# A convolution and attention hybrid on eight cores: the first half centred by the projection's own weights, the gates through DRAM, the key stores on another queue

## The chip, the cores and the metric

The kernel runs on the eight cores of one Trainium2 chip. Every core computes the outputs of its own 128 of 1024 positions for all eight images; the first stages are computed by every core for all positions, so that the cores exchange nothing. The metric is the device time of the slowest core. The engines are PE (TensorE, matmuls), DVE (VectorE), ACT (ScalarE), POOL (GpSimd) and SP (SyncE, which issues most DMAs; POOL issues some). Each has its own queue of instructions, worked off in order; semaphores hold an instruction until others are done.

## The reference

```python
x = L0_conv(x)      # normalized 1x1 convolution to q, k, v; 4 heads over 1024 positions; out_w; + x
t = tokens(x)       # (8 images, 1024 positions, 128 channels)
t = t + L1_attn(ln(t))   # 64 heads of width 2, q and k normalized, causal, @ w_proj.T
t = t + L1_ffn(ln(t))    # ln: mean and variance over the 128 channels
# L1_ffn(x):
feat = mean(x, axis=0)                       # over the 8 images
w = softmax(feat @ Wr + br)                  # (1024 positions, 8 experts)
h = relu(bn(x @ W1 + b1)); h = relu(bn(h @ W2 + b2))     # for each expert
y = h @ Wo + bo
return sum over experts of y * w
```

## The kernel before

The first attention takes the kernel up to about 641 us of its profiled execution. The change does not touch it except for one more pair of turned weights at the start.

Then comes the projection stage (641 to 757 us). The loop at L1499 (and its counterparts on the other engines) goes through ten items in turns: the core's own queries, its own keys, then the eight images' keys. For each item PE projects, ACT squares and copies, DVE normalizes. Then each float32 key is cut into three bf16 parts of falling size: ACT writes the high part (`hi`, L986), POOL the remainder (`rs`, L752), ACT the middle part (`md`, L975) and POOL the low part (`lo`, L742). The parts of two images share a buffer in turn, and so `hi` of an image waits until the store of the image two before it has landed. The stores to DRAM (`store_keys`, L611, three DMAs an image) stand in SP's queue, in between the loads of queries and keys (L604, L608, L595) for the second attention. The order of all these is written out by hand.

The second attention (757 to 1027 us) runs over 64 units of three score chunks: PE writes scores (L1264), ACT takes the exponential (L922), DVE applies the causal mask (L1589), PE weights the values (L1284). A pair of units ends in a copy by DVE (`copy_out`, L1598) and a store; the weighted values are loaded again in channel order (L551), and `attended` (L1614, L1616) divides them by their sums, in pieces that stand between the last units on DVE.

At the end every core has 1024 columns (8 images of 128 positions) in two halves of 512. For each half: projection plus residual (`projected`), a mean over channels by a matmul with equal weights, centring (`centred`), square, variance by the same kind of matmul, and the product with the reciprocal deviation (`normalized1`). Then eight experts run over both halves as 16 steps: PE's first layer (L1344) and second layer (L1348), ACT's rectifiers (L1009, L1013), DVE's product with the gate (L1680), PE's third layer (L1377), LAG steps behind. In between stand the second half's normalization (`second_half`), the router's logits (L1355, eight matmuls, one for each image), softmax, a transpose (L1360), eight matmuls that spread each expert's gate over all partitions (L1366), and eight that add the gated bias (L1371). `picked` (L1307) takes the last two pairs' rows by matmuls instead of a trip through DRAM.

Of the kernel before, what the change touches and what calls it, by code (L numbers as in the profile page):

```python
# [7 lines left out]
F32 = mybir.dt.float32  # L8
# [8 lines left out]
P = 128  # L17
# [156 lines left out]
SECOND, GATES, LAG = (3, 4, 5), (8, 10, 12), 13  # L174
# [100 lines left out]
def hybrid_kernel(nc, a, out):  # L275
# [4 lines left out]
    gst = nc.dram_tensor("gst", (GUARD_ROWS, B, NH1, OWN), BF16, kind="Internal").ap()  # L280
    attn = nc.dram_tensor("attn", (NU // 2, B, 4, VS, HALF), F32, kind="Internal").ap()

    with ExitStack() as ctx:
# [8 lines left out]
        WT = sb("WT", [P, 9 * P])  # L292
# [113 lines left out]
        sel = cut([NE, P])  # L406
# [21 lines left out]
        def wt(what):  # L428
            k, n = {"q0": (0, P), "k0": (P, P), "v0": (2 * P, P), "out": (3 * P, P),
                    "qk1": (4 * P, 2 * P), "v1": (6 * P, P), "proj": (7 * P, P), "out_c": (8 * P, P)}[what]  # L430
            return WT[:, k:k + n]

# [42 lines left out]
        TP = Steps(e_pe, ["z0", "pick0", "m0", "pick1", "va0", "z1", "m1", "va1", "lg", "tr", "wb", "bias"])  # L475
        TD = Steps(e_dve, [f"{n}{k}" for k in range(EARLY_PIECES) for n in ("r", "y")] + ["x0", "xc0", "ln0"]
                   + [f"{n}{k}" for k in range(EARLY_PIECES, len(ATTENDED)) for n in ("r", "y")]
                   + ["x1", "xc1", "ln1", "lg", "mx", "sub", "sum", "rec", "lw", "wt"])
        TA = Steps(e_act, ["sq0", "lv0", "sd0", "sq1", "lv1", "sd1", "exp", "wb"])
# [74 lines left out]

        @block.sync
        def _(sp):
# [54 lines left out]
            def store_keys(b):  # L611
                (CD if b == LAST else CG).after(sp, ("lo1", b))
                for row, n in ((0, 6), (6, 4), (10, 2)):
                    sp.dma_start(kst[b, :, :, row:row + n, :].rearrange("a h r t -> (a h) r t"),
                                 planes[PLANE[b]][:, 0:n, :]).then_inc(planes_stored[PLANE[b]], INC)
# [12 lines left out]
            for b in range(2):  # L628
                store_keys(b)
            sp.wait_ge(d_keys_set, 4)  # L630
            sp.wait_ge(q_stored, STORES_Q * INC)
            for q in range(2):
# [4 lines left out]
                store_keys(2 + q)  # L637
# [5 lines left out]
            for b in range(4, B):  # L643
                if b >= B - SOONER:
                    load_next(b - (B - SOONER))
                store_keys(b)
            for u in range(UNITS):
# [18 lines left out]
                if u % 2:  # L666
                    p = u // 2
                    if 0 < p <= PAIRS - PICKED:
# [16 lines left out]
        def _(pool):  # L685
# [43 lines left out]
            for i in range(TURNS):  # L729
# [1009 lines left out]
```

## Time and profile before

| | |
|---|---|
| median of 3 runs | 1106.26 us (1105.33 to 1109.01) |
| profiled execution | 1105.58 us |
| its span on the slowest core | 1103.8 us (eight cores: 1094.4 to 1103.8) |
| busy, share of the span | PE 90%, ACT 77%, DVE 70%, POOL 9% |
| chain that ended last, by engine | PE 43%, DVE 21%, ACT 17%, issue 8%, SP's queue 7% |

The shares are averages over stages with different limits. The chain of waits goes back from the last instruction to whatever released each step; its parts change from PE and DVE in the first attention to SP's queue and DMAs around 705 to 735 us, to ACT in the second attention and to PE at the end. All rows below are of the slowest core, in us from the start of its span.

### The profile page before, as it was taken

What the parts mean: (1) busy time and instruction counts of PE and PEld (TensorE: products, weight loads), DVE (VectorE), ACT (ScalarE), POOL (GpSimd) and SP (SyncE); (2) the same over time, 40 slices, a digit from 0 to 9 for tenths busy, and PEclk for the clock granted to TensorE, in tenths of its full rate; (3) what the DMA queues carried; (4) which work ended last, traced back from release to release, by engine and by line L of the source; (5) the groups of instructions that cost most, each with busy time, mean ns of one, the idle gap of its engine ahead of it and who ended that gap; (6) DMA issues with size and microseconds to landing.
All of it is one profiled execution on the core that took longest, in us unless ns stands there. A gap on an engine that the chain in (4) does not pass through costs nothing.

```text
span 1103.8 us, 27605 instructions; the slowest of 8 cores (1094.4 to 1103.8 us)
## 1 busy us (share of the span) xinstructions
PE 989.8 (90%) x11667; PEld 467.2 (42%) x11667; DVE 771.6 (70%) x1354; ACT 845.6 (77%) x949; POOL 104.0 (9%) x132
## 2 busy tenths in 40 slices
PE   5789999999999999999999788937889989899898
PEld 3245445454454554544554335621223323233353
DVE  3659989889899898998995557537444545447614
ACT  4557888888888888888876456857889989999461
POOL 2000000000000000000000006633003003031200
PEclk9589999999999999999999998966899999999999
DMA  6001010101011110101011102356413223221000
GB/s 173 1 20 40 21 40 21 40 22 40 21 40 33 27 40 21 40 21 40 21 41 30 30 1 57 138 211 210 123 45 87 61 55 80 60 71 51 6 1 20
DMA packets 58215, 57.91 MB, mean 52 GB/s; under 512 B 17302, under 2 KB 52436, under 8 KB 58092
## 3 DMA queue, kind: packets, MB, share of 16 engines
q1 hardware_dynamic: 56032, 55.22, 18.2%
q8 instruction: 93, 1.52, 0.6%
q0 software_dynamic: 2048, 0.91, 0.4%
q14 instruction: 30, 0.25, 0.1%
q10 hardware_dynamic: 12, 0.00, 0.0%
HBM read 22.02 MB, written 17.29 MB: 36 GB/s over the span
## 4 chain that ended last, share of the span: by engine, by line
PE 43%; DVE 21%; ACT 17%; issue 8%; SPq 7%; DMA 3%; POOL 1%; ACTq 0%; DVEq 0%; POOLq 0%
ACT arena L922 10%; DVE arena L1433 8%; PE ps L1102 7%; DVE arena L1484 6%; PE ps L1121 5%; PE ps L1140 5%; SPq L604 4%; PE ps L1055 3%; ACT arena L884 3%; DVE arena L1444 3%; PE ps L1284 3%; PE ps L1077 3%; PE ps L1264 2%; PE ps L1052 2%; PE ps L1200 1%
## 5 line engine op out<-in xcount | busy, mean ns | idle before, releaser
L1433 DVE TENSOR_TENSOR arena<-arena 128x1024 f32<-128x1024 f32 x256 | 300.7, 1218 | 27.3 <-ACT arena L812 27.2
L884 ACT ACTIVATE arena<-ps 128x1024 f32<-128x1024 f32 x256 | 251.8, 1028 | 47.6 <-PE ps L1106 46.5
L922 ACT ACTIVATE arena<-ps 128x1536 f32<-128x1536 f32 x192 | 260.7, 1573 | 24.0 <-PE ps L1264 17.3
L1589 DVE TENSOR_TENSOR arena<-arena,mask 128x128 f32<-128x128 f32 x512 | 117.6, 292 | 128.4 <-ACT arena L922 128.3
L1484 DVE TENSOR_TENSOR arena<-ps,arena 128x1024 bf16<-128x1024 f32 x128 | 156.2, 1220 | 51.1 <-PE ps L1077 49.0
L1102 PE MATMUL ps<-arena 32*128 32x256 f32 x2048 | 168.5, 404 | 22.1 <-ACT arena L884 8.6
L1284 PE MATMUL ps<-arena 128*9 128x512 f32 (+7 forms) x2048 | 166.7, 423 | 6.6 <-DVE arena L1589 6.6
L858 ACT ACTIVATE arena<-ps 128x1024 bf16<-128x1024 f32 x128 | 131.3, 1027 | 47.8 <-PE ps L1077 45.4
L1140 PE MATMUL ps<-arena 128*32 128x256 f32 x2048 | 139.6, 387 | 9.4 <-ACT Yall L869 5.5
L1121 PE MATMUL ps<-arena,same 128*32 128x256 f32 x2048 | 132.3, 388 | 0.7 <-ACT arena L884 0.7
L1264 PE MATMUL ps<-Yall,arena 51*128 51x512 bf16 (+7 forms) x768 | 92.9, 303 | 30.7 <-ACT arena L922 13.4
L1102 PEld LDWEIGHTS ps<-arena 32*128 32x128 f32 x2048 | 92.8, 189 | 56.7 <-issue 26.3
L1077 PE MATMUL ps<-arena 32*128 32x512 bf16 x512 | 103.1, 400 | 6.1 <-DVE arena L1484 4.4
L1264 PEld LDWEIGHTS ps<-Yall,arena 51*128 51x128 bf16 x768 | 37.2, 96 | 131.8 <-ACT arena L922 57.3
L1140 PEld LDWEIGHTS ps<-arena 128*32 128x32 f32 x2048 | 58.9, 110 | 75.9 <-issue 23.4
L1444 DVE TENSOR_TENSOR arena<-arena 128x1024 bf16<-128x1024 bf16 (+2 forms) x192 | 88.5, 461 | 0.2
L1106 PE MATMUL ps<-arena,minus_same 32*128 32x256 bf16 x1024 | 85.1, 272 | 0.0
L1121 PEld LDWEIGHTS ps<-arena,same 128*32 128x32 f32 x2048 | 57.2, 110 | 57.3 <-issue 29.2
L728 POOL MEMSET arena<- 128x1024 f32 x1 | 1.9, 1929 | 619.5 <-PE ps L1140 619.5
L1284 PEld LDWEIGHTS ps<-arena 128*9 128x9 f32 x2048 | 37.7, 90 | 52.3 <-DVE arena L1589 31.1
L1077 PEld LDWEIGHTS ps<-arena 32*128 32x128 bf16 x512 | 25.1, 93 | 79.4 <-issue 29.5
L1055 PE MATMUL ps<-X,WT 128*128 128x512 f32 x64 | 38.7, 697 | 8.0 <-ACT arena L884 7.0
(196 smaller groups left out, 898.8 us busy)
## 6 DMA issues: line engine op xcount, KB each, us to landing
arena<-arena SPq DMA_DIRECT2D x128, 128.0 KB, 2.7
arena<-kst SPq DMA_DIRECT2D x128, 96.0 KB, 2.3
kst<-arena SPq DMA_DIRECT2D x8, 768.0 KB, 3.5
X<-in_x SPq DMA_DIRECT2D x8, 512.0 KB, 10.2
kst<-arena SPq DMA_DIRECT2D x8, 512.0 KB, 4.4
attn<-arena SPq DMA_DIRECT2D x120, 18.0 KB
kst<-arena SPq DMA_DIRECT2D x8, 256.0 KB, 4.7
qst<-arena SPq DMA_DIRECT2D x12, 128.0 KB, 2.5
```

Source lines behind the costliest of these rows:

```text
L858: act.activation(seen[u // 2 % 3][:, 2 * (u % 2):2 * (u % 2) + 2, :].rearrange("p n k -> p (n k)"), pair("first", u), ACT.Copy).then_inc(b ...
L884: act.activation(slots[:, 2 * duo:2 * duo + 2], pair("scores", 2 * t + duo).rearrange("p (n s q) -> p n s q", n=2, s=2), ACT.Exp, scale=SC ...
L922: act.activation(ring[:, u % 4, c * BPC * HALF:(c + 1) * BPC * HALF], bank(BPC * (f % 2), BPC), ACT.Exp).then_inc(d_exp, 1)
L1077: mm = pe.matmul(half(o, n), qh[b % 2][rows, at:at + P], half(kh[b % 2][rows], half_of_keys), start=True, stop=True)
L1102: pe.matmul(o, kf[b % 2][rows, key:key + P], qf[b % 2][rows, at:at + QS], start=True, stop=False)
L1121: mm = pe.matmul(bank(7)[H * n:H * (n + 1), 0:QS], same[:, :], e[:, n * QS:(n + 1) * QS], start=p == 0 and s == 0, stop=p == SUB - 1 and s ...
L1140: mm = pe.matmul(bank(6)[D0 * n:D0 * (n + 1), 0:QS], V0[b % 2][:, v:v + D0], e[:, n * QS:(n + 1) * QS], start=p == 0 and s == 0, stop=p == ...
L1264: mm = pe.matmul(o, Kt[u % 4][row:row + QP, j * P:(j + 1) * P], Qt[q % 3][row:row + QP, b, :, OWN_T * j:OWN], start=True, stop=True)
L1284: mm = pe.matmul(o, V1[:, b, j, VS * (4 * s + g):VS * (4 * s + g + 1)], ring[:, (2 * p + g // 2) % 4, at:at + n], start=j == 0, stop=j == ...
L1433: dve.tensor_tensor(e, e, spread_r[g % 2].rearrange("p n q -> p (n q)"), ALU.mult).then_inc(b_norm, 1)
L1444: dve.tensor_tensor(v[:, :, 0:left, :], v[:, :, 0:left, :], v[:, :, left:2 * left, :], ALU.max)\
L1484: dve.tensor_tensor(v, pair("second", u), v, ALU.max).then_inc(b_both, 1)
```

## The change

There are five parts.

1. The first half is centred by weights. A tenth block of turned weights, `proj_c`, is the projection with its mean over channels taken out. PE writes the centred projection plus the centred residual into one bank (`first_half_projected`), right behind the last score chunk, and the plain projection into another. ACT squares out of the bank; DVE multiplies out of it. The mean matmul and the centring by DVE go, for the first half alone.
2. DVE's pieces stand in another order (`PIECE_AT`), so that the four that the first half still lacked come two units earlier. The second picking moves behind the first expert step.
3. The router's mean over images is one reduction on DVE, with one matmul in place of eight. The gates go to DRAM and are loaded back spread over all partitions, in place of eight matmuls and a copy by ACT. The bias is one matmul, which DVE adds to the residual. The third layer runs 14 steps behind instead of 13.
4. The key stores of images 0 to 6 move from SP's queue to POOL's; the last image's stays with SP.
5. POOL no longer builds the selection matrix that the spreading matmuls used.

```diff
-SECOND, GATES, LAG = (3, 4, 5), (8, 10, 12), 13
+SECOND, GATES, LAG = (3, 4, 5), (8, 10), 14
+PIECE_AT = {54: (0,), 55: (1,), 56: (2,), 57: (3,), 58: (4,), 59: (5,), 60: (8, 9), 61: (10, 11), 62: (6,), 63: (7,)}
...
+        def store_keys(eng, b):
+            for row, n in ((0, 6), (6, 4), (10, 2)):
+                eng.dma_start(kst[b, :, :, row:row + n, :].rearrange("a h r t -> (a h) r t"),
+                              planes[PLANE[b]][:, 0:n, :]).then_inc(planes_stored[PLANE[b]], INC)
...
@@ SP @@
-            for b in range(2):
-                store_keys(b)
...
                 for u in (2 * q, 2 * q + 1):
                     load_keys(u)
-                store_keys(2 + q)
...
-            for b in range(4, B):
-                if b >= B - SOONER:
-                    load_next(b - (B - SOONER))
-                store_keys(b)
+            for u in range(SOONER):
+                load_next(u)
+            CD.after(sp, ("lo1", LAST))
+            store_keys(sp, LAST)
...
+            TD.after(sp, "wt")
+            sp.dma_start(gates, wT[0:NE, :]).then_inc(w_stored, INC)
+            sp.wait_ge(w_stored, INC)
+            every = gates.rearrange("(o e) i -> o e i", o=1).to_broadcast([P, NE, OWN])
+            sp.dma_start(wB, every).then_inc(w_spread, INC)
@@ POOL, behind the low parts of a turn @@
+                    if oldest < B:
+                        CG.after(pool, ("lo1", oldest))
+                        store_keys(pool, oldest)
@@ ACT @@
-                TD.after(act, f"xc{th}")
-                TA.done(act.activation(half(den, th), half(num, th), ACT.Square), f"sq{th}")
+                if th:
+                    TD.after(act, "xc1")
+                else:
+                    TP.after(act, "c0")
+                TA.done(act.activation(half(den, th), half(num, th) if th else bank(1), ACT.Square), f"sq{th}")
...
@@ PE @@
-            mm = pe.matmul(bank(6)[:, 0:P], WR[:, 3, :], centre_w[:, :], start=True, stop=True)
+            for k, w in enumerate((3, 7)):
+                mm = pe.matmul(bank(6)[:, k * P:(k + 1) * P], WR[:, w, :], centre_w[:, :], start=True, stop=True)
...
+            def first_half_projected():
+                pe.wait_ge(d_exp, UNITS * NCH - 1)
+                TD.after(pe, "y11")
+                pe.matmul(bank(1), wt("proj_c"), half(num, 0), start=True, stop=False)
+                TP.done(pe.matmul(bank(1), centre_w[:, :], half(Xo, 0), start=False, stop=True), "c0")
+                TP.done(pe.matmul(bank(2), wt("proj"), half(num, 0), start=True, stop=True), "z0")
+            def first_half_varied():
+                TA.after(pe, "sq0")
+                TP.done(pe.matmul(bank(0), mean_w[:, :], half(den, 0), start=True, stop=True), "va0")
...
+                if f == UNITS * NCH - 1:
+                    first_half_projected()
+                if f == UNITS * NCH + 2:
+                    first_half_varied()
...
+                if n == 1:
+                    picked(1)
                 second_half(n)
                 if n == GATES[0]:
-                    TD.after(pe, "ln1")
-                    for b in range(B):
-                        mm = pe.matmul(bank(7)[:, 0:NE], Yt[:, b * OWN:(b + 1) * OWN], Wr[:, :], start=b == 0,
-                                       stop=b == B - 1)
-                    TP.done(mm, "lg")
+                    TD.after(pe, "ft")
+                    TP.done(pe.matmul(bank(7)[:, 0:NE], feat, Wr[:, :], start=True, stop=True), "lg")
...
-                if n == GATES[2]:
...
-                    for e in range(NE):
-                        mm = pe.matmul(bank(6, 2)[:, e * OWN:(e + 1) * OWN], sel[0:NE, e, :], wT[0:NE, :],
-                                       start=True, stop=True)
...
+                if n == GATES[1] + 1:
+                    TD.after(pe, "wt")
+                    TA.after(pe, "sd1")
+                    TP.done(pe.matmul(bank(6)[:, 0:OWN], bo[:, :], wT[0:NE, :], start=True, stop=True), "bias")
@@ DVE @@
             projected(0)
-            centred(0)
+            normalized1(0)
             copy_out(PAIRS - 1)
-            normalized1(0)
...
+            TD.after(dve, "ln1")
+            TD.done(dve.reduce_sum(feat, Yt.rearrange("p (b i) -> p i b", b=B), AX_X), "ft")
...
-            TA.after(dve, "wb")
+            for th in range(2):
+                TP.after(dve, "bias")
+                v = half(Xo, th).rearrange("p (b i) -> p b i", i=OWN)
+                bias = bank(6)[:, 0:OWN].rearrange("p (o i) -> p o i", o=1).to_broadcast([P, B // 2, OWN])
+                TD.done(dve.tensor_tensor(v, v, bias, ALU.add), f"b{th}")
+            dve.wait_ge(w_spread, INC)
```

PE's queue before, from the last score chunk's values to the first expert steps (`num` and the weights lie in X, `den` and the copies in arena; L1314 projection, L1307 picking, L1317 mean, L1320 variance, L1344 and L1348 experts):

```order
L1284 MATMUL ps<-arena 9x4x32 x4
L1284 MATMUL ps<-arena 9x4x16 x4
L1314 MATMUL ps<-X,WT 128x512
L1307 MATMUL ps<-arena 32x128 x8
L1317 MATMUL ps<-Xo,mean_w 128x512
L1307 MATMUL ps<-arena 32x128 x8
L1320 MATMUL ps<-arena,mean_w 128x512
L1344 MATMUL ps<-Yall,X 128x512 x2
L1348 MATMUL ps<-arena,X 128x512
```

PE's queue now, from the values of the pair before the last (L1290) on (L1302 and L1303 centred projection, L1304 plain projection, L1309 variance):

```order
L1290 MATMUL ps<-arena 9x4x16 x4
L1302 MATMUL ps<-X,WT 128x512
L1303 MATMUL ps<-Xo,centre_w 128x512
L1304 MATMUL ps<-X,WT 128x512
L1290 MATMUL ps<-arena 9x512 x4
L1290 MATMUL ps<-arena 9x4x112 x4
L1290 MATMUL ps<-arena 9x4x96 x4
L1309 MATMUL ps<-arena,mean_w 128x512
```

The projection stands ahead of the last pair's values and the variance in the midst of them; behind the values only the first picking is left ahead of the experts.

PE's queue before, at the gates (L1366 spreads them, L1371 adds the bias, L1377 is the third layer):

```order
L1348 MATMUL ps<-arena,X 128x512
L1366 MATMUL ps<-arena 128x128 x8
L1371 MATMUL ps<-arena,bo 128x128 x8
L1344 MATMUL ps<-Yall,X 128x512
L1348 MATMUL ps<-arena,X 128x512
L1377 MATMUL ps<-arena,X 128x512
```

PE's queue now, from the transpose (L1372) on (L1356 and L1362 are the expert layers, L1376 the bias):

```order
L1372 MATMUL ps<-ident,Yall 8x128
L1356 MATMUL ps<-Yall,X 128x512
L1362 MATMUL ps<-arena,X 128x512
L1376 MATMUL ps<-arena,bo 128x128
L1356 MATMUL ps<-Yall,X 128x512
L1362 MATMUL ps<-arena,X 128x512
```

One narrow matmul is left of sixteen. Two more steps of L1356 and L1362 follow before the first third-layer matmul, which stands eight matmuls and the bias behind the transpose.

POOL's queue before, in a middle turn of the projection stage (L742 low parts, L752 remainders, L737 clears a buffer):

```order
L742 TENSOR_TENSOR arena<-arena 128x512 x2
L752 TENSOR_TENSOR arena<-arena 128x512 x2
L737 MEMSET Yall 128x2048
L742 TENSOR_TENSOR arena<-arena 128x512 x2
L752 TENSOR_TENSOR arena<-arena 128x512 x2
```

POOL's queue now, at the same place (L751 low parts, L564 stores, L764 remainders, L746 clears):

```order
L751 TENSOR_TENSOR arena<-arena 128x512 x2
L564 DMA kst<-arena 128x3072
L564 DMA kst<-arena 128x2048
L564 DMA kst<-arena 128x1024
L764 TENSOR_TENSOR arena<-arena 128x512 x2
L746 MEMSET Yall 128x2048
```

Three DMAs now stand between an image's low parts and the remainders of the next one; SP's queue has lost 21 of them.

## Rows read from the trace of the kernel before

**Rows 1.** ACT's timeline, projection stage: start, us, engine, line, instruction [idle before <-releaser].

```profile
706.15 1.15 ACT L986 ACTIVATE arena<-arena 128x512 bf16<-128x512 f32 x2 [0.74 <-DMA kst<-arena]
...
726.84 1.15 ACT L986 ACTIVATE arena<-arena 128x512 bf16<-128x512 f32 x2 [8.42 <-DMA kst<-arena]
...
739.96 1.15 ACT L986 ACTIVATE arena<-arena 128x512 bf16<-128x512 f32 x2 [4.81 <-DMA kst<-arena]
...
757.49 4.13 ACT L922 ACTIVATE arena<-ps 128x1536 f32<-128x1536 f32 x3 [6.41 <-DVE arena L1570]
```

**Rows 2.** POOL's timeline, the same stage.

```profile
698.41 2.28 POOL L742 TENSOR_TENSOR arena<-arena 128x512 bf16<-128x512 f32 x2 [4.64 <-ACT arena L975]
...
712.37 2.28 POOL L742 TENSOR_TENSOR arena<-arena 128x512 bf16<-128x512 f32 x2 [2.90 <-ACT arena L975]
...
740.67 2.27 POOL L752 TENSOR_TENSOR arena<-arena 128x512 f32<-128x512 f32 x2 [3.70 <-ACT arena L986]
```

**Rows 3.** SP's DMA queue in its timeline: key stores, and one load of weighted values.

```profile
721.23 1.84 SPq L614 DMA_DIRECT2D kst<-arena  x3
...
733.99 15.19 SPq L614 DMA_DIRECT2D kst<-arena  x9
...
1008.30 5.33 SPq L551 DMA_DIRECT2D arena<-attn  x8
```

**Rows 4.** PE's timeline, from the last values to the end.

```profile
1027.27 4.07 PE L1284 MATMUL ps<-arena 128*9 128x512 f32 x64 [1.33 <-DVE arena L1589]
...
1032.90 1.94 PE L1307 MATMUL ps<-arena 128*32 128x128 f32 x16
...
1042.52 2.60 PE L1344 MATMUL ps<-Yall,X 128*128 128x512 f32 x4 [2.26 <-DVE Yall L1647]
...
1046.62 1.27 PE L1344 MATMUL ps<-Yall,X 128*128 128x512 f32 x2
...
1063.11 1.85 PE L1355 MATMUL ps<-Wr,Yall 128*128 128x8 f32 x16
...
1071.97 2.05 PE L1366 MATMUL ps<-arena 8*128 8x128 f32 x16
...
1076.89 2.08 PE L1344 MATMUL ps<-Yall,X 128*128 128x512 f32 x2
...
1081.71 1.02 PE L1344 MATMUL ps<-Yall,X 128*128 128x512 f32 x2
1082.57 1.02 PE L1348 MATMUL ps<-arena,X 128*128 128x512 f32 x2
...
1087.72 12.90 PE L1377 MATMUL ps<-arena,X 128*128 128x512 f32 x26
```

**Rows 5.** Busy us by stretch: PE, PEld, DVE, ACT, POOL; then clock, DMA, GB/s.

```profile
698.00:733.00 35.00, 27.57 (x188) 18.25 (x187) 17.01 (x21) 25.55 (x53) 20.27 (x17) 0.90 0.44 161
...
1076.90:1081.70 4.80, 4.80 (x7) 2.03 (x7) 0.00 (x0) 1.55 (x2) 0.00 (x0) 0.55 0.00 0
```

**Rows 6.** Timelines of ACT (the first row) and DVE at the end.

```profile
1018.89 8.41 ACT L922 ACTIVATE arena<-ps 128x1536 f32<-128x1536 f32 x6
...
1041.68 0.69 DVE L1647 TENSOR_TENSOR Yall<-X,arena 128x512 f32<-128x512 f32 x1 [4.46 <-ACT arena L1001]
...
1068.64 0.28 DVE L1673 COPY arena<-ps 8x128 f32<-8x128 f32 x1 [2.12 <-PE ps L1360]
```

**Rows 7.** DMA issues: engine, count, KB each, median us from issue to landing.

```profile
arena<-arena SPq DMA_DIRECT2D x128, 128.0 KB, 2.7
...
X<-in_x SPq DMA_DIRECT2D x8, 512.0 KB, 10.2
kst<-arena SPq DMA_DIRECT2D x8, 512.0 KB, 4.4
...
out<-arena SPq DMA_DIRECT2D x2, 256.0 KB, 2.1
```

**Rows 8.** POOL's groups of instructions after 757.5: busy us, mean ns | idle before.

```profile
L551 POOL DMA_DIRECT2D X<-attn x40 | 23.3, 585 | 235.7 <-DMA attn<-arena 235.7
```

More of the change, by code:

```diff
@@ L280, in hybrid_kernel @@
     gst = nc.dram_tensor("gst", (GUARD_ROWS, B, NH1, OWN), BF16, kind="Internal").ap()
+    gates = nc.dram_tensor("gates", (NE, OWN), F32, kind="Internal").ap()
     attn = nc.dram_tensor("attn", (NU // 2, B, 4, VS, HALF), F32, kind="Internal").ap()
@@ L994, in spread_of @@
             def spread_of(th):
-                TD.after(act, f"xc{th}")
-                TA.done(act.activation(half(den, th), half(num, th), ACT.Square), f"sq{th}")
+                if th:
[3 more added lines that the diff above has]
+                TA.done(act.activation(half(den, th), half(num, th) if th else bank(1), ACT.Square), f"sq{th}")
                 TP.after(act, f"va{th}")
-                TA.done(act.activation(half(den, th), bank(6 if th else 2), ACT.Ln, bias=eps_c[:, 0:1]), f"lv{th}")
+                TA.done(act.activation(half(den, th), bank(6 if th else 0), ACT.Ln, bias=eps_c[:, 0:1]), f"lv{th}")
                 TA.after(act, f"lv{th}")
@@ L1019, in _ @@
                     TA.done(act.activation(lw, lg, ACT.Exp), "exp")
-                if n == GATES[2]:
-                    TP.after(act, "wb")
-                    TA.done(act.activation(wB.rearrange("p e i -> p (e i)"), bank(6, 2), ACT.Copy), "wb")
         @block.tensor
@@ L1311, in _ @@
             pe.wait_ge(pick_loaded, INC)
-            pe.wait_ge(d_exp, UNITS * NCH - 1)
-            TD.after(pe, f"y{EARLY_PIECES - 1}")
-            TP.done(pe.matmul(bank(0), wt("proj"), half(num, 0), start=True, stop=True), "z0")
             picked(0)
-            TD.after(pe, "x0")
-            TP.done(pe.matmul(bank(1), mean_w[:, :], half(Xo, 0), start=True, stop=True), "m0")
-            picked(1)
-            TA.after(pe, "sq0")
-            TP.done(pe.matmul(bank(2), mean_w[:, :], half(den, 0), start=True, stop=True), "va0")
-            TA.after(pe, "sd0")
             pe.wait_ge(d_exp, UNITS * NCH)
@@ L1376, in _ @@
                     pe.wait_ge(g_w, m + 1)
-                    pe.matmul(bank(4 + m // NE), Wo[:, m % NE, :], h2w[m % 2], start=False, stop=m % NE == NE - 1,
+                    pe.matmul(bank(4 + m // NE), Wo[:, m % NE, :], h2w[m % 2], start=m % NE == 0, stop=m % NE == NE - 1,
                               skip_group_check=True).then_inc(g_y3, 1)
@@ L1656, in _ @@
             projected(1)
-            centred(1)
+            TP.after(dve, "m1")
+            TD.after(dve, "x1")
+            TD.done(dve.tensor_tensor(half(num, 1), half(Xo, 1), bank(7), ALU.subtract), "xc1")
             normalized1(1)
+            TD.after(dve, "ln1")
+            TD.done(dve.reduce_sum(feat, Yt.rearrange("p (b i) -> p i b", b=B), AX_X), "ft")
             TP.after(dve, "lg")
@@ L1682, in _ @@
                 dve.wait_ge(g_y3, (th + 1) * NE)
+                TD.after(dve, f"b{th}")
                 dve.tensor_tensor(res[th], bank(4 + th), half(Xo, th), ALU.add).then_inc(g_res, 1)
```

56 lines of the change are left out of this document (17 added, 39 removed).

## The prediction, made before the changed kernel was run

> **What bounds the kernel now.** I read the page first, then the timelines of the three places that the diff touches: the head projection of the second attention (640 to 757 us, "projection stage" below), the last scores, and the mixture of experts behind them. The long second attention between them (757.5 to 1027.3) is not edited: there ACT follows one exponential with the next, and a start that comes earlier by x moves its end by x.
>
> In the projection stage the reader is to see ACT standing still. The high part of image 4's keys (L986) starts at 726.84 after 8.42 us of waiting, that of image 5 at 739.96 after 4.81 [rows 1]. Both wait until an older image's key store has landed, since the buffer is reused. Those stores are late because of SP's order, not because of their data: image 2's keys were done at 714.65 (POOL's L742, 712.37 plus 2.28) [rows 2], but SP reached their store at 721.23, behind queries and keys that it loads first, and the stores of images 3 to 5 took it from 733.99 to 749.18 [rows 3]. The end of this chain is the exponential that starts at 757.49, from which ACT runs on.
>
> At the end PE sets the time. Behind the last values (1027.27, 4.07 us) it is interrupted by a chain that goes back and forth: projection, residual on DVE, mean, centring on DVE, square on ACT, variance, logarithm, root, product on DVE, and only at 1042.52 the first expert matmul [rows 4]. Later 32 passes that spread the gates and add the bias fill 1071.97 to 1076.89, and the three matmuls behind them run at a granted clock of 0.55, mostly at the lower of its two levels, 1.2 GHz [rows 4, 5].
>
> **The change, part by part.** Sums are made against the profiled execution, 1105.58 us (span 1103.8 plus 1.8 around it); the median of the runs shown is 1106.26, 0.7 more.
>
> *Front of the experts.* After the last scores PE now issues the centred projection (two matmuls) and the plain one, once the last exponential but one is done: the last six take 8.41 from 1018.89 and so end at 1027.30, one takes 1.33, so 1025.97 [rows 6]. A matmul of 512 columns takes 0.86 (1081.71 to 1082.57) [rows 4]: three end at 1028.7. The 64 values (4.07) end at 1032.8, with the variance matmul (0.86) between them 1033.6, and the first picking of rows, 1.94 in the row, at 1035.5. The normalized half is there before: the square can start at 1027.9, the variance matmul stands behind three of the eight key blocks and ends near 1031.9, and logarithm, root and product are passes over 512 columns like the product's 0.69 [rows 6], so 1034.1 with a tenth between them. PE is therefore the later, and the first expert matmul starts at 1035.5, 7.0 before 1042.52. The second picking is no longer hidden in the wait: it stands between the first second-layer matmul and step 2. From 1035.5: two first layers to 1037.2, the second layer to 1038.2 (ACT's pass behind the first matmul, another of about 0.7, is done by 1037.3), picking 1.9, so step 2 at 1040.1 instead of 1046.62 [rows 4]. Gain 6.5.
>
> *Router.* Sixteen passes of 1.85 become two, 0.23 [rows 4]: 1.6. The reduction over images that DVE does instead, 1024 elements a lane, lies behind the last normalization and has two expert steps (four matmuls, 3.4 us) to hide in; with no such cover it would cost twice the 0.69 of a pass over 512, 1.4.
>
> *Gates and bias.* 1071.97 to 1076.89 is 4.92 us; one pair of passes stays, an eighth of the 2.05, 0.26 [rows 4]: 4.7. With these narrow passes gone the slow stretch behind them should go: 4.8 us for three matmuls of 0.86 [rows 5], gain 2.2.
>
> *What is added there.* The gates go to DRAM and come back as 512 KB. The transposed gates were ready at 1068.92 [rows 6]; less 6.5 and 1.6 that is 1060.8. (DVE's and ACT's small steps from the logits to there are the same as before.) The store lands in about 2.1 (the output's row), 1063; the load in 2.7 (a spread of 128 KB) to 4.4 (512 KB of keys) [rows 7] plus some 0.5 of issue: 1066.2 to 1067.9, and the first weighted tile 0.8 later. PE wants it at step 14, eight matmuls (6.9) and the bias behind the transpose of 1060.2, at about 1067.5. So the wait is between nothing and 1.2; I take 0.5. Behind it on DVE stand all weighted tiles, on PE all of the third layer: a later load costs its whole lateness. Bias on DVE (two additions) lies inside this wait. The longer lag puts one more third-layer matmul in the tail, where DVE and PE take turns and one takes 0.99 (12.90 for 13) instead of 0.86 [rows 4]: 0.13.
>
> *Earlier pieces and start.* Two of DVE's small pairs move up by two units, before the masks of the next ones; they fit in DVE's gaps or delay a mask by some tenths: 0.2. At the start one more 128 by 128 matmul and 128 more columns of a copy: 0.3, at most the 0.86 of a whole matmul.
>
> Sum of the end: 6.5 + 1.6 + 4.7 + 2.2 = 15.0, less 0.5, 0.13, 0.2 and 0.3, gives 13.9.
>
> *Stores of keys.* Seven images' stores (three DMAs each) leave SP's queue for POOL's, each right behind the last low part and ahead of the next image's remainders. The price is the time a store holds POOL. The trace shows POOL issuing DMAs at 585 ns, but with 32 rows or fewer each [rows 8]; a store has 128 partitions. Lower bound 3 x 0.585 = 1.75 us an image; upper bound SP's own 15.19 for nine, 5.1 an image [rows 3]. I take 2.0, nearest to POOL's own row.
>
> With 2.0: two stores stand before image 2's low part, 4.0, of which 2.90 was idle before it [rows 2]; it ends at 715.8. Image 0's store needed 5.5 from the end of its low part (700.69) until ACT went on at 706.15 [rows 1, 2]; so image 2's is there at 721.3 and ACT resumes 5.5 earlier than 726.84. To the next wait ACT has 8.31 us of work (739.96 less 4.81 less 726.84): 729.6. Image 3's low part ends near 722.4 (715.8, store 2.0, remainders 2.27, low part 2.28), its store lands near 727.9, so the second wait vanishes and image 5's high part starts at 729.6, 10.4 earlier. What is late next is POOL: image 4's low part ends about 1.7 behind that point, 731.3, its store holds POOL to 733.3, the remainders of image 5 (2.27) end at 735.6, before 742.94 [rows 2]. Gain 7.3. From there to the exponential at 757.49 DVE's chain is unchanged; with some tenths for POOL's third and sixth store beside it I count 6.7.
>
> A bound from POOL alone: from 698.41 to 712.37 it was busy for all but 2.90, so up to 709.5 if nothing waits; three low parts (2.28), three remainders (2.27) and five stores D more end the remainders of image 5 at 723.1 + 5D [rows 2]. At D = 2 that is 733.1, under the 735.6 above; at D = 4.0 it is the 742.94 of before, and nothing is gained; at 5.1, 5.6 us are lost.
>
> The Trainium skill (DMA: Bandwidth & Descriptors, "Issuing engines are not separate DMA queues") says that DMAs from all engines run on the same 16 DMA engines, so that a second issuer saves only issue time, usually small. By that the store stretch would give some 2 us instead of 6.7, a total of 1090. The trace speaks against it here: what delayed image 2's store was its place behind other DMAs in SP's order.
>
> Sum: 1105.6 - 13.9 - 6.7 = **1085.0 us**.
>
> **Rivals.** *POOL becomes the pace (1092 to 1097).* The same bound, D of 4 to 5.1: no gain or a loss of 5.6 in the projection stage, the end's 13.9 stays. For it: three DMAs of 128 rows are more than the trace shows POOL doing, and DVE is busy 17.0 of the 35 us of 698 to 733 [rows 5]; if POOL could issue only while DVE rests, 2.0 would become about 4. Against: 585 ns hardly depends on the size in the rows there are. The Trainium skill (SBUF — State Buffer, "SBUF: two separate sides") warns of just this: while DVE runs an operation in a two-port mode, GpSimd cannot write its descriptors. By that rule the time would be the 1092 of this rival if most of DVE's work here were of that kind.
>
> *Gates late (about 1091).* If the load takes the 10.2 us of the slowest 512 KB row [rows 7], the first weighted tile is there at 1074, 6.4 behind PE's need. For: 128 partitions on eight cores read the same 4 KB. Against: that row is from the start, when all loads compete, and here the queues are empty.
>
> *Slower than before.* POOL's stores again, past the point where they eat the end's gain: 5(D - 4.0) over 13.9, D over 6.8 us, 2.3 us a DMA, for instance 1110 at D = 7.7. Nothing in the rows is that dear.
>
> *The change does not start the experts earlier.* If DVE's masks of the last unit or the half load came so late that the projected half waits, the 6.5 shrinks to some 2 and the sum is 1089. The half's pieces were loaded by issues that end at 1013.63, 14 us before the last exponential [rows 3], so I hold it unlikely.
>
> **Numbers.** Both gains (forecast): 0.60, own range 1080 to 1090. POOL the pace: 0.17. Gates late: 0.10. Experts not earlier: 0.03. More than forecast, because POOL's additions no longer collide with DVE's last casts: 0.05, about 1078. Slower: 0.05. Range 1078 to 1096: from the rival below to nearly the upper bound of a store. A measurement tells about 0.3% (3 us) from no change; faster 0.92, same 0.03, slower 0.05.
>
> **What would show it.** L986 without waits of 8 and 5 us, ACT's unbroken exponentials from about 751; POOL's store DMAs at 0.6 to 0.7 us each; first expert matmul 13 to 14 (7.0 of the end, 6.7 of the projections) before 1042.5; no stretch at 0.55 behind the gates; PE's wait at the first third-layer matmul under 1.5 us. The forecast is wrong if a store DMA takes over 1.3 us on POOL, if the third layer starts late by several us, or if a new wait of SP's loads opens the second attention.

## The result, and the profile after

The changed kernel takes 1094.3 us in the median of 14 runs, against 1107.5 of before: a ratio of 0.9899 (0.9873 to 0.9926). Forecast was 1085.0, with a range of 1078 to 1096. So it became faster, but by 11 (the ratio) to 13 us (the medians), not by 20.6. The profiled execution took 1092.1 (span 1090.0, on core 3). Times of one kernel scatter upwards when the cores of a die are granted a lower clock; so I also give the median span over all eight cores of the runs without that: 1099.2 before, 1086.3 after, 12.9 less. The kernel before was timed again beside each group of experiments; its median span was 1099.2 beside e1 to e4, 1099.1 beside e5 to e8 and 1100.3 beside e9 to e12, so a difference of about one us between two of these medians tells nothing.

The traces hold all eight cores, and each is cut at three points: POOL's first clearing memset of the projection stage (L737 before, L746 after), exponential f = 6 (f counts the exponentials from 0; before, f = 6 is the one at 757.49 in [rows 1]), and the end of the last exponential. Stretches are means over the cores of one profiled execution, in us; "waits" are ACT's waits between f = 6 and that end, summed up to 775 and behind it.

| kernel | memset to f = 6 | waits to 775 | waits later | last exponential to end | median span | ratio to before |
|---|---|---|---|---|---|---|
| before | 81.0 | 1.1 | 15.3 | 74.5 | 1099.2 | 1 |
| after | 76.7 | 2.4 | 16.1 | 62.3 | 1086.3 | 0.9899 |
| e1 stores alone | 76.7 | 2.4 | 15.0 | 74.3 | 1098.1 | 0.9978 |
| e2 end alone | 80.3 | 0.6 | 15.4 | 62.3 | 1087.3 | 0.9901 |
| e3 memset early | 77.2 | 0.8 | 16.6 | 62.4 | 1084.7 | 0.9876 |
| e4 stores interleaved on SP | 72.7 | 0.1 | 17.8 | 62.5 | 1079.6 | 0.9828 |
| e5 e4 with pauses on POOL | 78.2 | 1.8 | 15.1 | 62.3 | 1087.5 | 0.9869 |
| e9 e4 with the memset early | 72.8 | 1.2 | 15.6 | 62.3 | 1078.7 | 0.9802 |
| e10 e9, query loads on POOL | 71.1 | 0.7 | 0.2 | 62.2 | 1061.7 | 0.9758 |

**The end.** PE's timeline after, core 3, which answers [rows 4] (start, length, line, operation, count):

```profile
1026.53 1.12 PE L1302 MATMUL ps<-X,WT 128*128 128x512 f32 x2
1028.35 1.02 PE L1304 MATMUL ps<-X,WT 128*128 128x512 f32 x2
1034.38 1.91 PE L1329 MATMUL ps<-arena 128*32 128x128 f32 x16
1036.22 1.98 PE L1356 MATMUL ps<-Yall,X 128*128 128x512 f32 x4
1039.27 1.93 PE L1329 MATMUL ps<-arena 128*32 128x128 f32 x16
1041.13 1.13 PE L1356 MATMUL ps<-Yall,X 128*128 128x512 f32 x2
...
1057.48 0.28 PE L1369 MATMUL ps<-Wr,arena 128*128 128x8 f32 x2
...
1063.06 0.48 PE L1376 MATMUL ps<-arena,bo 8*128 8x128 f32 x2
...
1068.73 1.02 PE L1380 MATMUL ps<-arena,X 128*128 128x512 f32 x2
...
1073.02 13.76 PE L1380 MATMUL ps<-arena,X 128*128 128x512 f32 x28
```

The last exponential ends at 1027.75. The first expert matmul starts 8.47 behind it (15.2 before), step 2 13.4 behind it (19.3 before); router and bias are down to 0.28 and 0.48; nothing waits ahead of the third layer. DVE has the gates in time:

```profile
1063.59 1.28 DVE L1677 TENSOR_TENSOR Xo<-Xo,ps 128x512 f32<-128x512 f32 x2 [1.85 <-PE ps L1376]
1067.01 1.29 DVE L1684 TENSOR_TENSOR arena<-arena 128x512 f32<-128x512 f32 x2 [2.14 <-DMA arena<-gates]
```

Its first weighted tile starts 1.7 before PE's first third-layer matmul. The stretch behind the last exponential is 62.2 to 62.3 on every core. Before, it was 76.5 on three cores and 73.2 to 73.5 on the other five: core 5, from which I read, is one of the three (with 0 and 1) on which the bias passes take 3.1 instead of 1.95 and the matmuls behind them run at half the clock, 2.1 more. Two of the five met the lower clock there as well: on cores 6 and 7 it comes with the next matmuls and costs 1.7. PE of core 7 before:

```profile
1075.09 1.95 PE L1371 MATMUL ps<-arena,bo 8*128 8x128 f32 x16
...
1078.12 1.92 PE L1348 MATMUL ps<-arena,X 128*128 128x512 f32 x2
```

These two cores had gained 1.2 to 1.4 at the front, where some of the first expert matmuls of the six others ran at the lower clock: step 2 stands 18.1 behind the last exponential on 6 and 7, and 19.3 to 19.6 on the others.

**The projection stage.** ACT, POOL and DVE after, core 3, answering [rows 1, 2, 3] (in brackets the idle time before, and what ended it). Core 3 here and core 5 there enter the stage at the same time (676.28 and 676.24).

```profile
713.72 3.11 POOL L751 TENSOR_TENSOR arena<-arena 128x512 bf16<-128x512 f32 x2 [0.69 <-ACT arena L980]
717.13 1.63 POOL L564 DMA_DIRECT2D kst<-arena  x3 [0.30 <-POOL arena L751]
718.78 2.28 POOL L764 TENSOR_TENSOR arena<-arena 128x512 f32<-128x512 f32 x2
721.02 2.26 POOL L751 TENSOR_TENSOR arena<-arena 128x512 bf16<-128x512 f32 x2
723.58 1.63 POOL L564 DMA_DIRECT2D kst<-arena  x3 [0.30 <-POOL arena L751]
...
736.07 2.27 POOL L764 TENSOR_TENSOR arena<-arena 128x512 f32<-128x512 f32 x2
...
751.87 3.53 POOL L782 MEMSET X<- 128x4096 bf16 x1
```

```profile
719.44 4.39 DVE L1521 SCALAR_TENSOR_TENSOR arena<-arena 128x512 f32<-128x512 f32 x1 [0.29 <-ACT arena L958]
723.76 1.40 DVE L1534 SCALAR_TENSOR_TENSOR arena<-arena,qkw 128x512 f32<-128x512 f32 x2
...
750.81 0.41 DVE L1571 CAST arena<-arena 128x512 bf16<-128x512 f32 x1
751.87 3.82 DVE L1571 CAST arena<-arena 128x512 bf16<-128x512 f32 x1
```

```profile
ACT arena L991 <- DMA kst<-arena: 5.7, 3, 2.3
```

```profile
752.04 2.84 ACT L927 ACTIVATE arena<-ps 128x1536 f32<-128x1536 f32 x2 [3.79 <-DVE arena L1573]
755.82 1.45 ACT L927 ACTIVATE arena<-ps 128x1536 f32<-128x1536 f32 x1 [0.94 <-PE ps L1270]
759.13 1.45 ACT L927 ACTIVATE arena<-ps 128x1536 f32<-128x1536 f32 x1 [1.86 <-PE ps L1270]
761.28 1.45 ACT L927 ACTIVATE arena<-ps 128x1536 f32<-128x1536 f32 x1 [0.69 <-PE ps L1270]
763.55 25.63 ACT L927 ACTIVATE arena<-ps 128x1536 f32<-128x1536 f32 x19 [0.82 <-PE ps L1270]
793.10 1.45 ACT L927 ACTIVATE arena<-ps 128x1536 f32<-128x1536 f32 x1 [3.92 <-PE ps L1270]
```

ACT's waits of 8.4 and 4.8 for key stores are gone (three waits are left, 5.7 in all, the longest 2.3). But POOL now runs almost without a gap from 698 to 727. An operation of DVE that takes 0.69 elsewhere takes 4.39 beside it: it starts 0.66 behind the first of four tensor operations of POOL and ends 0.55 behind the last, when POOL turns to its DMAs. Over the whole stage, DVE's operations of this kind (`scalar_tensor_tensor` on 512 columns, 0.69 to 0.74 alone) run over by 14 to 18 us in sum on a core, the longest taking 3.8 to 4.5; before, it was 4 to 7 us, and none took over 1.8. At 751.87 DVE's second cast starts with POOL's memset and ends 0.3 behind it. DVE's casts and ACT before, core 5:

```profile
754.22 2.44 DVE L1568 CAST arena<-arena 128x512 bf16<-128x512 f32 x1
```

```profile
764.17 27.05 ACT L922 ACTIVATE arena<-ps 128x1536 f32<-128x1536 f32 x20 [0.49 <-PE ps L1264]
793.68 1.45 ACT L922 ACTIVATE arena<-ps 128x1536 f32<-128x1536 f32 x1 [2.45 <-PE ps L1264]
```

After, f = 6 comes 5.4 earlier, and then ACT waits four times within 12 us. The 25th exponential from there starts at 793.10 after and at 793.68 before: on this core 0.6 is left of the earlier start. Cores 2 and 3 are the worst, with 4.3 of waits up to 775; on the other six it is 1.7.

### The profile page after: what moved, and what is told of

The parts are those of the page before. It is cut to its first block and busy times, and to the rows that moved or that the text cites. A ratio compares the mean times of both kernels' runs of the same rounds, so it can differ in the third digit from the quotient of the medians.

```text
span 1090.0 us, 27527 instructions; the slowest of 8 cores (1081.1 to 1090.0 us)
## 1 busy us (share of the span) xinstructions
PE 983.8 (90%) x11627; PEld 460.9 (42%) x11627; DVE 786.5 (72%) x1356; ACT 845.7 (78%) x948; POOL 113.2 (10%) x151
## 3 DMA queue, kind: packets, MB, share of 16 engines
q1 hardware_dynamic: 53168, 44.74, 16.1%
## 5 line engine op out<-in xcount | busy, mean ns | idle before, releaser
L1290 PE MATMUL ps<-arena 128*9 128x512 f32 (+7 forms) x2048 | 168.8, 428 | 6.2 <-DVE arena L1592 6.2
L737 POOL MEMSET arena<- 128x1024 f32 x1 | 1.9, 1934 | 620.1 <-PE ps L1146 620.1
L1290 PEld LDWEIGHTS ps<-arena 128*9 128x9 f32 x2048 | 38.0, 90 | 54.0 <-DVE arena L1592 30.2
L557 POOL DMA_DIRECT2D X<-attn x40 | 23.2, 583 | 237.0 <-DMA attn<-arena 237.0
```

Of the source, the lines that this page charges most:

```text
L1290: mm = pe.matmul(o, V1[:, b, j, VS * (4 * s + g):VS * (4 * s + g + 1)], ring[:, (2 * p + g // 2) % 4, at:at + n], start=j == 0, stop=j == ...
```

## Experiments

**e1 and e2: each half of the change alone.** e1 is the kernel before plus this, with SP's own stores of those images removed; e2 is the changed kernel with exactly this undone:

```
+                    if oldest < B:
+                        CG.after(pool, ("lo1", oldest))
+                        store_keys(pool, oldest)
```

> The kernel before with one part of the change alone: the stores of seven images' keys go from SP's queue to POOL's; the end of the kernel stays as it was. In the profiles before and after, the mean over the eight cores is: exponential f = 6 starts at 757.4 before and 752.1 after, the exponentials end at 1025.8 before and 1022.6 after. Theory A (the stores bring the 5.3 us at f = 6, and what was then lost again is lost between f = 6 and the end of the exponentials): f = 6 near 752, exponentials end near 1022.5, behind them 73 to 76.5 as before, so the time is about 3 us shorter, a ratio of 0.997. Theory B (SP's loads alone set the pace of the second attention, a start is worth nothing at its end): f = 6 near 752, exponentials end near 1026, ratio 1.000. What I had predicted: 6.7 us, ratio 0.994.

> The changed kernel with the key stores back in SP's queue in the order of before: the end's part alone. Behind the last exponential I expect 62.3 us on every core, as in the changed kernel, against 73.2 to 76.5 before. Theory A: exponentials end at the old mean, near 1026, so the time is 3 us above the changed kernel, ratio to before about 0.992. Theory B: exponentials end where those of the changed kernel do, ratio 0.990, the whole gain is the end's. What I had predicted: 13.9 us, ratio 0.9875.

e1: ratio 0.9978 (0.9955 to 1.0001). e2: 0.9901 (0.9864 to 0.9938). By the median spans the stores bring 1.1 alone and 1.0 on top of the end, neither clear of the scatter (the interval of e1 reaches 1, and the ratio of e2 is that of the changed kernel); the end brings 11.9 alone. The end is nearly all of it, and 6.7 for the stores lies outside the interval of e1, which ends at 5. In e1, f = 6 comes 4.3 earlier, as in the changed kernel, and 1.3 of that is taken back by ACT's waits up to 775.

**e3: the memset of 3.5 us moved into POOL's wait ahead of image 4's low part.**

```
                         CG.done(pool.tensor_tensor(rest[d], n[d], to[:, d, :], ALU.subtract), (f"rs{d}", old))
+                    if old == 4:
...
+                        pool.memset(Qt[2].rearrange("p b h i -> p (b h i)"), 0.0).then_inc(d_last_set, 1)
```

> The changed kernel with one instruction of POOL moved: the 3.5 us memset of the last head group's queries goes from behind the last store into POOL's 4.4 us of waiting ahead of the low part of image 4. Theory A (the second cast of DVE, 3.82 us instead of 0.42, is held by this memset, the last image's store on SP comes 3.4 late with it, and SP's loads behind it too): the cast falls to about 0.4, the last image's store is issued near 753 instead of 756.4, the exponentials end about 3 us earlier in the mean of the cores (1019.5), the time 1091. Theory B (the loads set the pace whatever the start): the cast falls as well, the end of the exponentials stays near 1022.6 and the time near 1094. If the cast stays at 3.8, the memset is not what held it.

Ratio 0.9876 (0.983 to 0.9923), which does not tell it from the changed kernel; the median span falls by 1.6. POOL and DVE of core 4:

```profile
727.86 3.51 POOL L768 MEMSET X<- 128x4096 bf16 x1
```

```profile
721.05 3.20 DVE L1535 SCALAR_TENSOR_TENSOR arena<-arena,qkw 128x512 f32<-128x512 f32 x2
...
728.07 0.69 DVE L1522 SCALAR_TENSOR_TENSOR arena<-arena 128x512 f32<-128x512 f32 x1 [0.29 <-ACT arena L959]
728.68 1.41 DVE L1535 SCALAR_TENSOR_TENSOR arena<-arena,qkw 128x512 f32<-128x512 f32 x2
```

```profile
752.02 0.42 DVE L1572 CAST arena<-arena 128x512 bf16<-128x512 f32 x1
```

The second cast is back at 0.42 and the waits up to 775 fall from 2.4 to 0.8: the memset was what held the cast. In its new place it lies beside DVE's operations with two inputs, and these keep 0.69 to 0.74 each. Of the 1.6, 1.0 arrives at the last exponential (f = 6 to there: 269.5 instead of 270.5); counted from the stage's start it is 0.6, as f = 6 comes 0.4 later, and not the 3 of theory A.

**e4: the stores on SP again, in another order.**

```
             sp.wait_ge(d_set, 3)
+            load_queries(0, (0,))
+            store_keys(0)
+            load_queries(0, (1,))
+            store_keys(1)
+            load_keys(0)
...
+            load_queries(1, (0,))
+            store_keys(2)
+            load_queries(1, (1,))
+            store_keys(3)
```

> The changed kernel with all key stores on SP again, but in another order than before: each store stands in the queue where its data are ready, between the halves of the query loads, and the key loads of units 1 to 3 go behind the store of image 3. POOL issues no store. If the old delay was SP's order alone (my prediction's reason) and POOL's two microseconds a store are a price, image 2's store is issued near 715 and lands near 721, the high part of image 4 starts near 722 instead of 724, exponential f = 6 at 750 or 751, the stretched operations of DVE (2 to 4 us instead of 0.69) become fewer, time 1090 to 1093. If instead the number of DMAs that one queue can issue is the limit, the high parts stay near 727 and 738 and the time is that of the end's part alone, 1094 to 1097.

Ratio 0.9828 (0.9786 to 0.987): 6.7 us better than the changed kernel by the median spans, with the same transfers and the same arithmetic. SP, DVE and ACT of core 5:

```profile
713.88 1.84 SPq L621 DMA_DIRECT2D kst<-arena  x3
```

```profile
715.37 0.69 DVE L1526 SCALAR_TENSOR_TENSOR arena<-arena 128x512 f32<-128x512 f32 x1 [0.29 <-ACT arena L963]
```

```profile
719.83 1.15 ACT L996 ACTIVATE arena<-arena 128x512 bf16<-128x512 f32 x2 [2.64 <-DMA kst<-arena]
```

From the memset to f = 6 it is 72.7, 8.3 less than before where the changed kernel gains 4.3. DVE's operations run over by 4 to 5 us in sum and none takes over 1.65, as before the change. The reason that I gave for the stores (SP's order) was right, and the remedy was not: the order alone is worth more than a second issuer.

**e5: e4 with a pause on POOL where the changed kernel stores.**

```
+                    if oldest < B:
+                        CG.after(pool, ("lo1", oldest))
+                        for _ in range(3):
+                            constant(pool.memset(WT[:, 0:3 * P], 0.0))
```

> The kernel with the stores interleaved in SP's queue, and on POOL, at each place where the changed kernel stores an image's keys, three small memsets one after the other instead (about 2 us, no DMA, into weights that are no longer used; they read nothing). From POOL's first clearing memset of the stage to exponential f = 6 the mean over the cores was 81.0 us before, 76.7 in the changed kernel, 72.7 with the stores interleaved. Theory A (what the stores cost on POOL is its time: its tensor operations come two microseconds later, run without a gap and then hold DVE's operations with two inputs in SBUF): this stretch goes back to 76 or 77, and DVE's operations of 0.69 last 2 to 4 us again, with no DMA on POOL at all. Theory B (what cost was the DMA from POOL, its descriptors or its later landing): the stretch stays at 72.7 to 73.5 and DVE's operations near 0.7.

The stretch goes from 72.7 to 78.2; on the three cores that kept a clock over 0.95 it is 76.9 to 77.4. POOL and DVE of core 7:

```profile
707.07 1.37 POOL L764 MEMSET WT<- 128x384 f32 x3
708.52 2.60 POOL L773 TENSOR_TENSOR arena<-arena 128x512 f32<-128x512 f32 x2
711.08 3.17 POOL L759 TENSOR_TENSOR arena<-arena 128x512 bf16<-128x512 f32 x2
```

```profile
710.10 3.13 DVE L1543 SCALAR_TENSOR_TENSOR arena<-arena,qkw 128x512 f32<-128x512 f32 x2 [1.12 <-ACT arena L918]
```

A pause of 1.5 us an image with no DMA in it costs about 4.5 us of the stage (72.7 to 77.3). So time on POOL is enough to lose what the better order gains, with no DMA in it. DVE's part of the forecast came half: its pair of 1.41 lasts 3.13, and its operations run over by 9 to 11 us in sum, twice that of e4; but none takes over 1.8, so the single holds of 3.8 to 4.5 of the changed kernel do not come back. How much of the 4.5 is POOL's own lateness and how much DVE's being held I can't separate: each of these kernels has both.

**e6, e7, e8, e11, e12: the end, one part undone each.** The edits: e6 puts the sixteen passes of the router back, e7 the eight pairs that spread the gates and ACT's copy, e8 the old front (projection, mean, centring and both pickings behind the values), e11 the old order of DVE's pieces, e12 the lag:

```
-PIECE_AT = {..., 59: (5,), 60: (8, 9), 61: (10, 11), 62: (6,), 63: (7,)}
+PIECE_AT = {..., 59: (5,), 60: (6,), 61: (7,), 62: (8, 9), 63: (10, 11)}
```

> The changed kernel with the router's product over the sixteen passes of before (eight images, no mean on DVE). Read from the end of the last exponential to the end of the span, which is 62.3 us on every core of the changed kernel. My prediction's term: 1.6 more, 63.9. If the passes lie in a wait that DVE's reduction or the gates set anyway: 62.3. If the reduction was in the way: less than 62.

> The changed kernel with the gates spread by eight pairs of narrow passes and a copy on ACT, as before, not through DRAM; bias and router stay as changed. From the end of the last exponential to the end of the span, 62.3 in the changed kernel. My prediction's terms: half of the 4.7 that gates and bias gave, so about 2.1 more, less the 0.5 of waiting for the gates, and up to 2.2 to 3.2 more where PE falls to its lower clock behind the narrow passes: 63.9 to 67. If the transport through DRAM is what costs, 61.5 or less. The 3.2 us by which the cores of the kernel before differ behind the exponentials (73.3 or 76.5) should come back if these passes cause them.

> The changed kernel with the front of the experts as before: the first half is projected behind all values, the mean is taken by a matmul, DVE centres, both pickings stand in between; gates, bias and router stay as changed. From the end of the last exponential to the end of the span, 62.3 in the changed kernel. My prediction's term: 6.5 more, 68.8. If the gates set the pace of the third layer anyway, part of it is hidden: 65 to 67. The first expert matmul should start 15.2 behind the last exponential's end instead of 8.5.

> The changed kernel with DVE's small pairs of the attended rows in the order of before (images in order, the last four pieces behind units 62 and 63). My prediction priced the move of two pairs at 0.2 lost. In the kernel before, PE waits 1.33 for DVE's masks ahead of the last values and 0.53 for the pieces; in the kernel with the old front and the new order of pieces it waits 0.25 and 0. Read from the end of the last exponential to the end of the span, 62.3 in the changed kernel: by my prediction 62.1 to 62.3; if the move is worth what the waits say, 63.4 to 64.

> The changed kernel with the lag of the third layer at 13 again instead of 14. In the changed kernel the gates are used first on DVE 1.7 us before PE asks for the first weighted tile, and a step of two matmuls is 1.7. By my prediction the longer lag costs 0.13 and spares a wait for the gates of about its 0.5: from the end of the last exponential to the end of the span 62.3 plus or minus 0.4. If the gates come too late for lag 13, 63 or more.

From the last exponential to the end, 62.3 in the changed kernel. Each row is read from the eight cores of one profiled execution:

| undone | measured, over the cores | difference | expected |
|---|---|---|---|
| e6 router | 63.8 to 64.0 | 1.6 | 1.6 |
| e7 gates | 64.5 to 64.9 | 2.2 to 2.6 | 1.6 to 4.7 |
| e8 front | 65.5 to 65.6 on four cores, 66.8 to 66.9 on four | 3.2 to 4.6 | 6.5, or 2.7 to 4.7 |
| e11 pieces | 69.4 to 71.0 | 7.1 to 8.7 | about 0, or 1.1 to 1.7 |
| e12 lag 13 | 62.8 to 63.6 | 0.5 to 1.3 | within 0.4 |

The surprise is e11. PE of core 7 there:

```profile
1018.37 0.52 PE L1290 MATMUL ps<-arena 128*9 128x128 f32 x16
1024.82 2.05 PE L1302 MATMUL ps<-X,WT 128*128 128x512 f32 x2 [5.93 <-DVE X L1619]
1026.66 1.69 PE L1303 MATMUL ps<-Xo,centre_w 128*128 128x512 f32 x2
```

The new front waits 5.93 us for the last piece of the first half, which DVE makes behind the last unit's masks, and PE comes out of that idle time on its lower clock (2.05 instead of 1.12). The front and the order of the pieces are worth something only together: with the new order and the old front (e8) PE no longer waits 1.3 and 0.5 at the values and the projection, which is one reason why e8 loses less than 6.5. The other is the clock: on four of its cores the first expert matmuls run at the higher level and step 2 stands 16.7 behind the last exponential, on the four others 18.0 to 18.1. In e7 the 3.2 us by which the old kernel's cores differ don't come back: behind eight pairs of narrow passes the matmuls take 1.12 a pair on all eight cores, behind the sixteen of before they took 2.08 on three, and on two more the lower clock came with the third matmul or before.

For the lag, PE of e12 on core 6:

```profile
1057.08 1.12 PE L1380 MATMUL ps<-arena,X 128*128 128x512 f32 x2 [0.24 <-DVE arena L1684]
```

With lag 13 PE waits 0.24 for the first weighted tile; on the four cores with a clock of 0.949 or more the end is 0.5 to 0.8 longer.

**e9 and e10: what a start is worth.** e9 is e4 with the memset of e3. e10 is e9 with the query loads of the later heads and the picking rows moved from SP's queue to POOL's; three loads of expert weights also move to a later place on SP:

```
+            load_queries(pool, 2)
...
+                        pool.wait_ge(d_qk, (u + 1) * NCH)
+                        load_queries(pool, q)
...
-                        load_queries(u // (2 * B) * 2 + u % 2 + 3)
```

> The kernel with the stores interleaved in SP's queue, and POOL's 3.5 us memset moved into its wait ahead of the low part of image 4. If the memset holds DVE's cast here too (2.45 us instead of 0.42 in the interleaved kernel), the way from POOL's first clearing memset to exponential f = 6, 72.7 us there, becomes about 70.5, and the time 1086 against 1088. If POOL's wait is too short there and the memset pushes image 4's low part back, 72.7 or more and no gain.

> As e9, and the query loads of the six later heads' groups and the picking rows go from SP's queue to POOL's, the expert weights to a later place in SP's queue; SP keeps the key loads and the stores of the attended rows. In all kernels so far ACT waits 16 to 18 us in sum between f = 6 and the end of the exponentials, in four groups where a new group of heads begins and SP has 8 us of query loads ahead of keys. Theory A (SP's issue is what these waits are for, and so what makes an earlier start worth less than it is): the sum of these waits falls below 8, the exponentials end some 8 us earlier, the time is near 1078. Theory B (the waits are for the memory or for DVE): the sum stays above 13, the time is that of e9.

e9: ratio 0.9802 (0.9754 to 0.9851); four of its traced cores have a clock of 0.94 or less, the others take 70.7 to 71.6 to f = 6, against 72.7 in e4. The interval of its ratio overlaps that of e4, so a gain over e4 is not shown. e10: 0.9758 (0.9699 to 0.9817), the best of all; its seven executions took 1065 to 1095, and the profiled one is the 1065.35. ACT of core 5:

```profile
750.43 2.84 ACT L932 ACTIVATE arena<-ps 128x1536 f32<-128x1536 f32 x2 [4.17 <-DVE arena L1581]
753.68 240.56 ACT L932 ACTIVATE arena<-ps 128x1536 f32<-128x1536 f32 x179 [0.41 <-PE ps L1278]
994.49 6.90 ACT L932 ACTIVATE arena<-ps 128x1536 f32<-128x1536 f32 x5 [0.25 <-PE ps L1278]
```

179 exponentials follow each other without a wait. The 15 to 18 us of waits that all the others have are SP's: in the changed kernel it issues 8 us of queries ahead of the keys that PE stands for (793.10 above is the first of these waits).

```profile
772.69 3.19 SPq L616 DMA_DIRECT2D X<-qst  x4
775.93 0.71 SPq L620 DMA_DIRECT2D X<-gst  x1
776.68 3.19 SPq L616 DMA_DIRECT2D X<-qst  x4
779.91 0.71 SPq L620 DMA_DIRECT2D X<-gst  x1
...
786.78 2.58 SPq L607 DMA_DIRECT2D arena<-kst  x4
```

The waits come in four groups, each behind such query loads. Ahead of the first group SP issues the expert weights too, so what that group owes to them e10 does not tell; the three others, 12.6 of 18.8 us on this core, stand behind queries alone. The waits also are what makes cores differ: their sum behind 775 lies between 13.4 and 18.8 over the cores of the changed kernel, where f = 6 to the last exponential takes 267.3 to 275.7, and in e10 the way from f = 6 to the last exponential is 251.0 to 251.6 on all eight. The time of a kernel is that of the slowest of eight, so these waits count with their largest sum, not their mean.

## Why the prediction missed, step by step

- *Which way, and the end:* right in direction. On core 5, which I had read, 76.5 would become 62.3, 14.2 against my 13.9. But the term of 2.2 for the slow stretch exists in full on three of eight cores only (2.1; 1.7 on two, nothing on three); the mean of the end is 12.3 and the median span falls by 11.9 (e2). Mis-sized by reading one core.
- *Front of the experts:* first matmul forecast 8.2 behind the last exponential, measured 8.47; step 2 12.8 against 13.4. The gain of 6.5 is not this edit's alone (e8: 3.2 to 4.6; e11: 7.1 to 8.7), and on core 5 some 1.2 of it is the lower clock of its first expert matmuls, a cost that the forecast did not name.
- *Earlier pieces, "0.2":* the step that I misjudged most, though the total hides it. I priced what the move costs and not what the front needs from it: I looked when the half was loaded, not where its pieces stand in DVE's queue.
- *Router, gates and bias:* 1.6 (e6), and 4.92 became 0.5. *Gate wait, 0.5:* none at lag 14. The longer lag, priced at 0.13 lost, gains 0.5 or more (e12).
- *Stores, 6.7: the step that failed.* D was right (0.30 of waiting plus 1.63, forecast 2.0). Wrong was what followed from it. Image 2's low part ended at 716.8 and not at 715.8, as POOL's pair took 3.11 beside DVE instead of 2.28. The way from a low part's end to ACT's going on, 5.5 by SP's row, is 7.2 with POOL as issuer (716.83 to 724.01), so image 4's high part came at 724.0 and not at 721.3; the remainders of image 5 end at 738.3 and not at 735.6. And the stage was not left alone: DVE is held beside a POOL that has no gaps. 76.7 instead of 81.0: 4.3 at f = 6. At the last exponential 2.1 is left, and in the median span the stores bring about 1 (e1, e2) in place of 6.7.
- *"A start earlier by x moves the end by x":* failed as well: ACT waits 16 us there that the forecast did not count. f = 6 to the last exponential takes 270.5 instead of 268.4, so 2.2 of the 4.3 were lost; 1.3 of it are waits up to 775, which go when the memset moves (e3). The case "more than forecast" had a collision of POOL with DVE's last casts going away; it became worse, 3.82 against 2.44 before.
- *The rivals:* the time lies in the range of "POOL becomes the pace", by luck: it named the right engine with the wrong mechanism. Its D of 4 to 5.1 was not seen, and POOL's DMAs did not wait for DVE to rest. It was mostly DVE that waited for POOL.
- The Trainium skill (SBUF — State Buffer, "Who interferes with whom") says that a DVE instruction with two inputs in SBUF is held up by a GpSimd instruction that reads SBUF and not by one that only writes it, and that casts may run in a mode that collides with GpSimd. The traces agree: 4.39 beside additions, 0.69 beside the memset (e3), 3.82 for a cast beside the same memset. It was to be read against DVE here, and I had read the same page for POOL's descriptors only.
- The Trainium skill (DMA: Bandwidth & Descriptors, "Issuing engines are not separate DMA queues") says that a second issuer saves only issue time, usually small. By it the stores were to bring some 2, and 1 to 2.1 is what they left; that the two are close is chance, as e4 gains 8.3 at f = 6 with one issuer, by the order alone. And in e10, 8 us of issue at a time taken off SP went with some 15 us of waits less, which is not small; here the measurement decides.

## What to carry to other kernels

Before a DMA goes to another engine's queue, move it within its own: the order was what delayed the stores here, and the second engine charged more than its issue time, because what it did next came later. If POOL and DVE work side by side, look what each does in the other's pauses; here DVE paid when POOL's gaps closed. An earlier start is worth what the next stage can use: sum that stage's waits by core first, as the slowest core sets the time.

## What I had not expected of the hardware

- An operation of DVE with two inputs in SBUF can wait for a whole run of POOL's tensor operations, not only for one: 4.39 us beside four of 1.13 each, until POOL stops for its 0.30 ahead of the DMAs. It is not always so: elsewhere in the same stage and in e5 the two take turns, and an operation of either then takes some 1.6. What decides between the two stays open.
- POOL issues DMAs no slower than SP here: 1.63 us for three of 128 partitions (SP 1.84 in e4), 0.57 for one of the small query loads (SP 0.71 and more). But from the first issue until ACT goes on a store takes 6.9 through POOL (717.13 to 724.01) and 6.0 through SP (e4, 713.88 to 719.83).
- Behind sixteen pairs of narrow passes matmuls ran at the lower clock on five of eight cores, on three of them from within the passes on (3.3 us in all) and on two a little later (1.7); behind eight pairs (e7) on none.
